# Reordering the small work around three batches of a shared-plus-expert feed-forward kernel

**Profile.** How to read it: one execution, slowest core, us unless ns; L and a number is a source line. 1 busy time by engine, 2 the same in 40 slices (tenths; PEclk the granted TensorE clock), 3 DMA queues, 4 the chain that set the end, 5 groups by cost and what they waited for, 6 DMA issues and landing times. The chain is left out here.

```text
span 297.0 us, 5623 instructions
## 1 busy us (share of the span) xinstructions
PE 291.1 (98%) x2024; PEld 272.6 (92%) x2024; DVE 224.1 (75%) x434; ACT 175.6 (59%) x292; POOL 21.9 (7%) x38
## 2 busy tenths in 40 slices
PE   8999999999999999999999999999999999999996
PEld 7999989999899988988999998988899998899995
DVE  2889888996868798896548978898625879788445
ACT  3787636873575654984147675686315578486431
POOL 0003310000200002100000100300000000300010
DMA  5997669762643666564212714865020543210001
GB/s 145 330 359 207 165 185 251 217 209 71 147 173 59 192 142 175 182 210 108 74 35 72 205 46 135 216 212 181 0 73 0 146 140 106 73 35 2 0 3 35
DMA packets 49471, 39.49 MB, mean 133 GB/s; under 512 B 17700, under 2 KB 41124, under 8 KB 49444
## 3 DMA queue, kind: packets, MB, share of 16 engines
q1 hardware_dynamic: 48772, 38.29, 44.1%
q0 software_dynamic: 256, 0.52, 0.8%
q10 hardware_dynamic: 416, 0.33, 0.3%
HBM read 34.93 MB, written 3.93 MB: 131 GB/s over the span
## 5 line engine op out<-in xcount | busy, mean ns | idle before, releaser
L1084 PE MATMUL up_gate<-hT_split,wi_split 128*128 128x256 f32 x576 | 77.5, 284 | 0.3 <-ACT hT_split L713 0.3
L1084 PE MATMUL up_lin<-hT_split,wi_split 128*128 128x256 f32 x576 | 76.9, 283 | 0.0
L1084 PEld LDWEIGHTS up_gate<-hT_split,wi_split 128*128 128x128 f32 x576 | 72.8, 192 | 0.7 <-ACT wi_split L549 0.5
L1084 PEld LDWEIGHTS up_lin<-hT_split,wi_split 128*128 128x128 f32 x576 | 72.6, 192 | 0.0
L793 DVE TENSOR_TENSOR prod<-up_lin,prod 128x512 f32<-128x512 f32 x64 | 44.0, 688 | 36.2 <-PE up_lin L1084 24.0
L555 ACT ACTIVATE prod<-up_gate 128x512 f32<-128x512 f32 x64 | 38.2, 597 | 49.6 <-PE up_gate L1084 29.8
L798 DVE TENSOR_TENSOR prod_split<-prod,prod_split 128x512 fp32r<-128x512 f32 x64 | 43.7, 683 | 1.4 <-ACT prod_split L559 0.6
L559 ACT CAST prod_split<-prod 128x512 fp32r<-128x512 f32 x64 | 39.2, 613 | 8.9 <-DVE prod L793 8.9
L780 DVE TENSOR_TENSOR wi_split<-raw,wi_split 128x1024 fp32r<-128x1024 f32 x32 | 38.7, 1221 | 0.9 <-ACT wi_split L544 0.8
L1118 PE MATMUL down<-wo_split,prod_split 128*128 128x512 f32 x136 | 36.3, 395 | 0.7 <-DVE prod_split L798 0.7
L544 ACT CAST wi_split<-raw 128x1024 fp32r<-128x1024 f32 x32 | 33.2, 1050 | 0.0
(11 more groups left out here) (88 smaller groups left out, 287.8 us busy)
## 6 DMA issues: line engine op xcount, KB each, us to landing
raw<-in_L_cond_Wi_dram SPq DMA_DIRECT2D x32, 512.0 KB, 5.0
raw<-in_L_cond_Wo_dram SPq DMA_DIRECT2D x16, 512.0 KB, 4.4
raw<-in_L_cond_sWi_dram SPq DMA_DIRECT2D x8, 256.0 KB, 5.7
out_dram<-out_sb SPq DMA_DIRECT2D x16, 128.0 KB, 1.8
x_sb<-in_x_dram SPq DMA_DIRECT2D x7, 256.0 KB, 3.0
h_spill<-h_blocks SPq DMA_DIRECT2D x28, 64.0 KB, 1.9
hT_blocks<-h_spill SPq DMA_DIRECT2D x7, 256.0 KB, 2.8
T_blocks<-in_L_cond_T_dram SPq DMA_DIRECT2D x48, 32.0 KB, 2.4
```

Source lines behind the costliest of these rows:

```text
L1084: last = nc.tensor.matmul(bank[:, j, :], wi_split[m][:, net, l, c, f * P:(f + 1) * P], hT_split[:, b % 2, r, c, :], start=i == 0, stop=i = ...
```

**Timings so far.**

- time, median of 3 runs: 299.32 us (298.81 to 300.42)
- the profiled execution's own time: 298.81 us
- its span in the profile: 297.0 us
- TensorE (PE) busy: 291.1 us, 98%
- VectorE (DVE) busy: 224.1 us, 75%
- ScalarE (ACT) busy: 175.6 us, 59%
- GpSimd (POOL) busy: 21.9 us, 7%
- granted TensorE clock, mean: 1.000
- DMA traffic: 39.49 MB in 49,471 packets

**Task.**

```python
def _gated_ffn(x, wi0, wi1, wo):
    g = jax.nn.gelu(x @ wi0, approximate=True)
    l = x @ wi1
    return g * l @ wo
...
# x: (8, 256, 256) float32; T: (100, 256, 256); d_ff 1024; 5 experts
h = x + jnp.einsum('bij,bjk->bik', T[steps - 1], x)
share_out = _gated_ffn(h, sWi0, sWi1, sWo)
wi0, wi1, wo = Wi0[label], Wi1[label], Wo[label]
hg = jax.nn.gelu(jnp.einsum('bsd,bdf->bsf', h, wi0), approximate=True)
hl = jnp.einsum('bsd,bdf->bsf', h, wi1)
expert_out = jnp.einsum('bsf,bfd->bsd', hg * hl, wo)
gate_in = jnp.concatenate([expert_out[:, 0], share_out[:, 0]], axis=-1)
weights = jax.nn.softmax(jax.nn.relu(gate_in @ g0) @ g1, axis=-1)
out = h + expert_out * weights[:, 0][:, None, None] + share_out * weights[:, 1][:, None, None]
```

**Patch.** Batch 1's T now comes in blocks like all later ones, is turned by VectorE behind the sixth tile into `T_sb`, and is split one tile later; TensorE's four transposes go. The product for batch 1's h moves from behind the seventh tile to behind the eighth. Batch 0's h rows go through DRAM with four stores and four loads instead of 16 transfers. In batch 2 the T of batch 4 is turned and split earlier, and one weight piece is split a tile earlier. In the pairs a weight piece of the down product changes places with the split of the turned h, and the last product's split moves ahead of the other piece. Single batches now wait for the two halves of the expert's down weights one by one.

```diff
-    TURN_T1, SPLIT_X1, SPLIT_T1 = 4, 4, 5
+    TURN_T1, SPLIT_X1, SPLIT_T1 = 5, 4, 6
...
+
+    h0_spill = nc.dram_tensor("h0_spill", (Q, Q, BLK, DC * SC * BLK), FP32, kind="Internal").ap()
...
         tT_ready, x_hi_done, tT_hi_done = sem("tT_ready"), sem("x_hi_done"), sem("tT_hi_done")
-        h0_turned, h0_landed = sem("h0_turned"), sem("h0_landed")
+        h0_turned, h0_spilled, h0_landed = sem("h0_turned"), sem("h0_spilled"), sem("h0_landed")
...
             if b == 2:
-                return {t: [(b + 1, k)] for t, k in ((2, 2), (3, 3), (5, 4))}
+                return {t: [(b + 1, k)] for t, k in ((2, 2), (3, 3), (4, 4))}
...
-            return spare[:, :, :] if b == 1 else tT_sb[:, :, :]
+            return T_sb[:, :, :] if b == 1 else tT_sb[:, :, :]
...
-            def load_T1():
-
-                step = sp.value_load(steps_sb[0:1, 1:2], min_val=1, max_val=K_STEPS)
-                sp.wait_ge(tT_ready, 1)
-                sp.dma_start(T_sb[:, :, :], T[bass.ds(step - 1, 1), :, :].rearrange("o (a p) k -> p (o a) k", p=P)
-                             ).then_inc(T_landed, 16)
-
-            def swap_h0_blocks():
+            def spill_h0_blocks():
...
                 sp.wait_ge(h0_turned, 1)
-                for g in range(Q):
-                    for q in range(Q):
-                        sp.dma_start(h_keep[g * BLK:(g + 1) * BLK, 0].rearrange("t c (k q r) -> t (c k) q r", k=DC, q=Q)[:, :, q, :],
-                                     h0_blocks[q * BLK:(q + 1) * BLK, g].rearrange("t c k r -> t (c k) r")
-                                     ).then_inc(h0_landed, 16)
+                for q in range(Q):
+                    sp.dma_start(h0_spill[q].rearrange("g t n -> t g n"),
+                                 h0_blocks[q * BLK:(q + 1) * BLK].rearrange("t g c k r -> t g (c k r)")
+                                 ).then_inc(h0_spilled, 16)
+
+            def load_h0_rows():
+
+                sp.wait_ge(h0_spilled, 16 * Q)
+                for q in range(Q):
+                    sp.dma_start(h_keep[:, 0].rearrange("p c (k q r) -> p (c k) q r", k=DC, q=Q)[:, :, q, :],
+                                 h0_spill[q].rearrange("g t (a r) -> (g t) a r", r=BLK)).then_inc(h0_landed, 16)
...
                 src = T[bass.ds(step - 1, 1), :, :]
-                if b > 2:
-                    sp.wait_ge(T_turned, b - 1)
+                wait(sp, T_turned, b - 1)
...
                 load_piece(1, k, label)
-            load_T1()
...
             sp.dma_start(g1_sb[:, :, :], g1.rearrange("(c p) n -> p c n", p=P)).then_inc(g1_landed, 16)
-            for n in range(2):
-                for k in WO:
-                    load_piece(n, k, label)
+            for k in WO:
+                load_piece(0, k, label)
+            load_T(1)
+            for k in WO:
+                load_piece(1, k, label)
...
-            swap_h0_blocks()
+            spill_h0_blocks()
...
             swap_h_blocks(1)
+            load_h0_rows()
...
             load_expert(3, WO[:1])
-            load_T(5)
...
             load_x(5)
+            load_T(5)
...
                 act.wait_ge(T_turned, b)
+                wait(act, h_ready, b - 1)
...
                         keep_h(3)
+                    if b == 2 and t == 5:
+                        T_hi(4)
...
                         x_hi(4)
-                        T_hi(4)
...
                 copy_small(b, SHARED, 0)
-                if b == 0:
-                    hT_hi(1)
...
                     piece_hi(b + 2, 1)
-                    hT_hi(2 * b)
+                if b < 3:
+                    hT_hi((1, 2, 4)[b])
...
                     if t == 0:
-                        hT_hi(a + 2)
+                        piece_hi(b + 1, WO[0])
...
                         keep_h(a + 2)
-                        piece_hi(b + 1, WO[0])
+                        hT_hi(a + 2)
+                prod_hi(g0 + TPN - 1, product_of_net(slot, TPN - 1, HI))
                 piece_hi(b + 1, WO[1])
-                prod_hi(g0 + TPN - 1, product_of_net(slot, TPN - 1, HI))
...
             def turn_T(b):
-                dve.wait_ge(T_blocks_landed, 16 * Q * SC * (b - 1))
+                dve.wait_ge(T_blocks_landed, 16 * Q * SC * b)
                 wait(dve, tT_lo_done, b)
-                nc.vector.transpose(tT_sb[:, :, :].bitcast(INT32).rearrange("p c (a r) -> p (c a) r", r=BLK),
+                nc.vector.transpose(turned_T(b).bitcast(INT32).rearrange("p c (a r) -> p (c a) r", r=BLK),
...
                 if b == 1:
-                    dve.wait_ge(h0_landed, 16 * Q * Q)
+                    dve.wait_ge(h0_spilled, 16 * Q)
...
                 if b == 0:
-                    dve.wait_ge(h0_landed, 16 * Q * Q)
+                    dve.wait_ge(h0_landed, 16 * Q)
...
                         piece_lo(n, k)
-                    if b in (0, 1) and t == H_TILE + 1:
-                        h_add(b + 1)
-                        turn_h(b + 1)
+                    if b == 1 and t == H_TILE + 1:
+                        h_add(2)
+                        turn_h(2)
...
                         net_lo(g0 + t - 1, *divmod(t - 1, TPN))
+                    if b == 0 and t == TURN_T1:
+                        turn_T(1)
...
                         turn_h(3)
+                    if b == 2 and t == 3:
+                        turn_T(4)
+                    if b == 2 and t == 5:
+                        T_lo(4)
                     if b == 2 and t == 6:
-                        turn_T(4)
                         x_lo(4)
-                        T_lo(4)
                 net_lo(g0 + TILES - 1, EXPERT, TPN - 1)
+                if b == 0:
+                    h_add(1)
+                    turn_h(1)
...
                 if b == 2:
-                    piece_lo(3, WO[1])
...
                     turn_h(4)
+                    piece_lo(3, WO[1])
...
                 gate_terms(b, SHARED)
-                if b == 0:
-                    hT_lo(1)
...
                     sum_parts(b, EXPERT, 0)
+                if b == 0:
+                    hT_lo(1)
...
                         gate_shift(a)
-                        hT_lo(a + 2)
+                        piece_lo(b + 1, WO[0])
...
                             turn_h(b + 2)
-                        piece_lo(b + 1, WO[0])
+                        hT_lo(a + 2)
...
                     net_tile(b, *divmod(t, TPN))
-                    if b == 0 and t == TURN_T1:
-                        turn_T1()
-                    if b in (0, 1) and t == H_TILE:
-                        h_product(b + 1)
+                    if b == 0 and t == TILES - 1:
+                        h_product(1)
+                    if b == 1 and t == H_TILE:
+                        h_product(2)
...
                 if b == 0:
-                    pe.wait_ge(tT_lo_done, 2)
...
                 pe.wait_ge(prod_lo_done, tiles_before(b) + TILES)
-                if b > 0:
-                    wo_in_place(b)
+                if b == 0:
+                    down_chunk(b, EXPERT, 0)
+                else:
                     pe.wait_ge(expert_summed[0], b)
-                down_chunk(b, EXPERT, 0)
-                if b > 0:
+                    for k in WO:
+                        pe.wait_ge(piece_split[k], b + 2)
+                        half_ = (k - WO[0]) * FPH
+                        down_chunk(b, EXPERT, 0, range(half_, half_ + FPH))
...
-            def turn_T1():
-
-                pe.wait_ge(T_landed, 32)
-                for j in range(SC):
-                    for a in range(SC):
-                        last = nc.tensor.transpose(spare[:, j, a * P:(a + 1) * P], T_sb[:, a, j * P:(j + 1) * P], ident)
-                last.then_inc(T_turned, 1)
...
                 for j in range(SC):

```

**Predicted.** The prediction took TensorE to bound the kernel. Removed transposes and three closing holes give about 1.9 us, a stall at batch 1 costs 0.3: 299.32 - 1.9 + 0.3 = 297.7 us, range 296.6 to 299.3.

**Effect.** The edit hardly moved the run time (-0.32%).

| | before | changed |
|---|---|---|
| time, median of 19 runs each | 299.13 us (298.42 to 300.42) | 298.21 us (297.09 to 299.13) |
| ratio to the kernel before | 1 | 0.9968, 95% interval 0.9957 to 0.998 |
| span of the profiled execution | 297.0 us | 296.4 us |

The changed kernel is faster, by 0.32%, about 0.9 us; 1.6 us were forecast.

The account below looks back on a forecast made before the run.

Parts of the forecast that it names:

- TensorE sets the time: Whole kernel: TensorE is busy 291.1 of 297.0 us, so only its own work and holes can give time back.
- The four transposes of batch 1's T: Start of batch 1: the four transposes leave TensorE, giving back 0.35 us up to the next tile.
- The hole before the product for batch 4: Batch 2: splitting T a tile or more earlier closes this 0.62 us hole, perhaps some 0.15 us deeper.
- The hole in the second pair: Last product's split no longer behind a weight piece on ScalarE: 0.65 us hole should close, perhaps some 0.15 us deeper.
- A stall of some 0.3 us at the turn from batch 0 to batch 1: Chain for batch 1's h about 1.5 us later, its use 0.35 us earlier: the 1.88 us lead goes, stall likely.
- The strongest way to a slower kernel: Batch 1's T lands late among the start's weight loads: about 3 us TensorE stall, 300.4 us; chance of slower 0.09.
- no other give-back than the one at batch 1: Whole sum: against about 1.9 us gained, only some 0.3 us is given back, at the turn to batch 1.

**Why the prediction was right in its direction and too large in its size.**

The forecast was 299.32 - 1.9 + 0.3 = 297.7 us, 1.6 us less than before. Measured were 298.21 us against 299.13 us, a ratio of 0.9968, some 0.9 us less: inside the range of 296.6 to 299.3 us, and a little over half of the expected gain. The outcome held likeliest, faster by over 0.5% (0.50), did not come; the one within 0.5% (0.41) did. The range held because it reached up to no gain at all: the sum missed a loss of 1.58 us.

The main cause of the small gain: the change removed about 2.2 us of TensorE's holes and work and opened 1.58 us of new ones in the first pair. There the turned h of batch 4 came 1 us too late, because its spill to DRAM went out 0.43 us behind a 512 KB weight load and took 5.32 us to the reload; a 16 KB packet of instructions that the delayed spill ran into has a part in these 5.32 us (below). With the spill put ahead of that load in SyncE's list, and nothing else altered, the kernel took 296.85 us, ratio 0.9929 (0.9907 to 0.9951), the spill took 3.13 us, and the first pair ran without a hole.

- *TensorE sets the time, so only its holes and its own work count.* Right. The starts of its matmuls, stretch by stretch, add up to 0.64 us less, and the span is 0.6 us shorter.
- *The four transposes of batch 1's T give back 0.35 us.* Right: 0.44 us on the stretch to batch 1's first tile, in the profiled execution.
- *The hole before the product for batch 4 closes, 0.62 us and some 0.15 us more.* Right. That product waited for the split of T; now T is split 3.6 us ahead of it, and the stretch from there to the first pair is 0.84 us shorter.
- *The hole in the second pair closes, 0.65 us and some 0.15 us more.* Right: the second pair is 0.74 us shorter. Not forecast were 0.22 us at the same place in the first pair, where the holes had been too short for the profile to name. With the reordering of the pairs alone on the kernel before, it took 298.05 us, ratio 0.9961 (0.9947 to 0.9975): as much as the whole change.
- *A stall of some 0.3 us at the turn from batch 0 to batch 1, as the chain for h comes 1.5 us later and its use earlier.* Half right. The spill of batch 1's h did begin 1.51 us later (37.06 against 35.55), but its way through DRAM does not take a fixed time. In the profile of the changed kernel it took 3.36 us to the reload, against 4.25 us in the kernel before, and the turned h was 0.72 us early. In two of three further kernels, which differ from the changed one only at the end of batch 2, it took 4.28 and 4.31 us; h was late, and two holes with their slow restarts (1.53 us for a tile instead of 1.44) cost 1.0 us together. So the four executions lost nothing twice and 1.0 us twice, where 0.3 us were forecast.
- *The strongest way to a slower kernel: batch 1's T lands late among the weight loads of the start, for a stall of about 3 us.* It did not come: T was split by 32.00 (31.31 + 0.69), and the product for batch 1's h started at 32.61, right behind the eighth tile (31.17 + 1.44).
- *The sum has no other give-back than the one at batch 1.* Wrong; this is the step that failed. At the end of batch 2 the prediction looked at VectorE and TensorE alone. The change started the product for batch 4 1.18 us earlier and put the turn of batch 4's h ahead of a weight split on VectorE, and so the turn came 2.3 us earlier (109.21 against 111.55 us). But SyncE's list has a weight load ahead of the spill, and that load waits for this split. The spill waited until 110.93, went out right behind the load, and needed 5.32 us to the reload instead of 3.60. The turned h was split at 120.47 (119.78 + 0.69) and wanted at 119.53.

A wait in the queue did not by itself cost the time. With a wait for the split left in place and only the load moved behind the reload, the spill was 1.14 us late, took 3.13 us, and the kernel took 296.9 us, ratio 0.9925 (0.9904 to 0.9947), without the hole. Nor was it the T load of batch 5, which the change had moved behind the reload: it stayed there in this run. With VectorE's old order alone put back, so that the load led the spill by 1.3 us, the spill took 3.64 us, and the kernel 297.02 us, ratio 0.9929 (0.9908 to 0.995).

The first pair's other hole, ahead of its third shared tile, follows from the first. ScalarE stood 5.10 us before its copy of the turned h, and the softmax and the pair's first gelu stand behind that copy in its list; the first product came late, and the third tile had to wait for its bank.

The 5.32 us have two parts by the packets of the trace. First, the load delayed the spill's own packets: they began 2.43 us behind the first issue, while the load's ran, and 0.82 us behind it with the load moved away. Second, five of its last packets ran only from 115.14 to 115.44, right behind a 16 KB packet of the instruction queue (114.09 to 115.16), and the last of its 64 counts came at 116.23, when the 63rd had come at 115.16. Had the reload started then, the turned h, which was split 4.2 us behind the reload's start, would have been ready near 119.4, just in time for 119.53: an estimate from these rows. So the load took the slack, and the instruction packet that the late spill met made most of the stall. That is read from one trace and not tested apart: in the three further kernels that are rid of the hole the spill's packets were through before the instruction packet began.

What is open: how much of the delay is in the reporting of ends. The Trainium skill, "DMA: Bandwidth & Descriptors", section "Queues, rings and completion order", says that a transfer's count on its semaphore is a strongly ordered write, which lands only behind every earlier write of the same DMA engine. By that rule a count can come later than the transfer's own packets. The trace agrees so far as the last count came 0.78 us behind the spill's last packet in the changed kernel, against 0.33 to 0.37 us in the five other kernels; but most of the delay lay in the packets themselves, and no run here tests the rule.

**What to carry to other kernels.**

An operation that is moved earlier on a compute engine gains nothing if its result leaves through a transfer queue whose next entry waits for what was moved behind it; so read the list of the queue along with those of the engines. A large load right ahead of a small, urgent spill delays the spill's own packets and can push them into other traffic: put the spill first. Where a chain is left with some tenths of a microsecond of slack behind a round trip through DRAM, count on part of the executions losing it.

**What was unexpected of the hardware.**

The same spill of 256 KB took 3.13 us from its first issue to the start of the reload with no load ahead of it (in two kernels), 3.60 to 3.64 us with a 512 KB load issued 1.3 us ahead (in three), and 5.32 us with that load 0.43 us ahead. Of the 5.32 us some 1.1 us passed between the 63rd and the last of its 64 counts, by the times behind a single 16 KB packet of instructions.

For batch 1's h, in the same place of the same lists, the spill took 3.36 and 3.22 us in two executions and 4.31 and 4.28 us in two others: the difference between a turned h that is early and a hole. The kernel before had 4.25 us there and hid it behind 1.88 us of slack. In the 2 us from the spill's first issue the DMA engines were 33 and 53% busy in the two short cases, and over 95% in the two long ones and in the kernel before: the time goes with the other traffic in these executions, though no run varied that traffic alone.
